# Output scaling of a delta-rule attention kernel: copied out of its bank by ScalarE, scaled by VectorE behind the block inversion

## What was changed

ScalarE copies the outputs from the bank into a tile `oc` behind the square, and the bank is free from then on. VectorE's `scale_outputs` reads `oc` and moves behind `lanes`, the inversion of the small diagonal blocks. GpSimd's squares of q move to the start of a body and its gating to the end of its work there; the gate gets two buffers. The stores go out in the body of the gating, into a scratch buffer with one plane more in front.

```diff
-        gate = sb("gate", [P, CB])
+        gate = sb("gate", [P, 2, CB])
+        oc = sb("oc", [P, CB])
...
             if lev == 0 and g == 1:
-                pe.wait_ge(S["t1"], it + 1)
+                pe.wait_ge(S["oc"], it + 1)
...
         act.activation(osq[:, :], o_ps, ACT.Square).then_inc(S["osq"], 1)
+        act.wait_ge(S["t1"], it + 1)
+        act.copy(oc[:, :], o_ps).then_inc(S["oc"], 1)
         silu(4, it + 2, u)
         silu(5, it + 2, u)
         act.wait_ge(S["qsq"], 2 * it + 1)
         silu(6, it + 2, u)
         act.wait_ge(S["rms"], it + 1)
+        act.wait_ge(S["og"], it + 2)
         act.activation(rt[:, :], rms_ps, ACT.Sqrt, bias=t["eps_rms"][:, :]).then_inc(S["rt"], 1)
...
     def scale_outputs(n):
+        dve.wait_ge(S["oc"], n + 1)
         dve.wait_ge(S["rt"], n + 1)
         dve.reciprocal(rt[:, :], rt[:, :]).then_inc(S["rr"], 1)
         dve.wait_ge(S["rr"], n + 1)
-        dve.tensor_tensor(rt[:, :], o_ps, rt[:, :], ALU.mult).then_inc(S["t1"], 1)
+        dve.tensor_tensor(rt[:, :], oc[:, :], rt[:, :], ALU.mult).then_inc(S["t1"], 1)
...
-        scale_outputs(it)
         conv(0, it + 2, h, c)
...
         lanes(it + 1)
+        scale_outputs(it)
...
     def body(it, u, h, c):                      # GpSimd
         pool.wait_ge(S["item"], it * NS + N0)
         make_gtri(it + 2)
-        pool.wait_ge(S["item_out"], it * NS + N0)
-        gate_outputs(it)
+        pool.wait_ge(S["oqs"], it + 1)
         pool.tensor_tensor(qsq[:, :].rearrange("p (b c) -> p b c", c=C), kq[:, u, :, R:], kq[:, u, :, R:],
                            ALU.mult).then_inc(S["qsq"], 1)
...
         pack(it + 1, 1 - u)
+        pool.wait_ge(S["item_out"], it * NS + N0)
+        gate_outputs(it, 1 - u)
         pool.wait_ge(S["osq"], it + 1)
```

More of the change, by code:

```diff
@@ L55, in build @@
         h_dram = nc.dram_tensor("h_dram", [N, D], F32, kind="Internal").ap()
-        o_dram = nc.dram_tensor("o_dram", [H, P, B, T], F32, kind="Internal").ap()
+        o_dram = nc.dram_tensor("o_dram", [H + 1, P, B, T], F32, kind="Internal").ap()
         xe_dram = nc.dram_tensor("xe_dram", [TRASH + N, D], F32, kind="Internal").ap()
@@ L445, in attention @@
             "t1", "sn", "y", "xo", "silu", "osq", "oqs", "rt", "gtri", "qm", "diag", "qsq",
-            "og", "stored", "passed", "sp_passed", "gate", "ud", "ul", "lane", "lanes", "zd", "zc", "zl", "p2l", "yl", "upc", "pad", "gpad")}
+            "og", "stored", "passed", "sp_passed", "gate", "ud", "ul", "lane", "lanes", "zd", "zc", "zl", "p2l", "yl", "upc", "pad", "gpad", "oc")}
         S["w"], S["wc"], S["wg"] = head["loaded"], head["loaded_c"], head["loaded_g"]
@@ L475, in _, with store @@
         def _(sp):
-            def store(h, c, it):
-                sp.wait_ge(S["og"], it + 2)
+            def store(h, c, n):
+                sp.wait_ge(S["og"], n + 2)
                 sp.sem_inc(S["sp_passed"], 1)
@@ L520, in inverses_in @@
                         sp.dma_start(yc[rows, :, qs], blk[:, :, 1, :]).then_inc(S["zl"], 16)
-            sp.sem_inc(S["stored"], 32)
+            sp.sem_inc(S["stored"], 16)
             blocks_out(0, 0)
@@ L542, in _ @@
                     inverses_in(it + 1)
-                    store(h, c, it)
+                    store(h if c == 0 else h + 1, (c - 1) % NC_, it)
+            store(H, NC_ - 1, IT)
             sp.wait_ge(S["stored"], 16 * (IT + 2))
@@ L703, in body @@
                 updates(3)
-                pe.wait_ge(S["oqs"], it + 1)
+                pe.wait_ge(S["oqs"], it + 2)
                 pe.matmul(rms_ps, t["one_d"][:, :], osq[:, :], start=True, stop=True).then_inc(S["rms"], 1)
@@ L742, in item @@
                     act.wait_ge(S["og"], it + 1)
-                    ins = act.activation(gate[:, :], bank, ACT.Silu)
+                    ins = act.activation(gate[:, u, :], bank, ACT.Silu)
                 elif kind == "kn":
@@ L974, in _ @@
             dve.memset(kd[R:, :, :], 0.0).then_inc(S["pad"], 1)
-            dve.memset(o_ps, 0.0)
+            dve.memset(oc[:, :], 0.0).then_inc(S["oc"], 1)
             dve.memset(rt[:, :], 1.0).then_inc(S["rt"], 1)
@@ L1056, in pack, with gate_outputs @@
                                  lo_hi(up[0:R, v, :, 0:R], 0, 1)).then_inc(S["upc"], 1)
-            def gate_outputs(n):
+            def gate_outputs(n, v):
                 pool.wait_ge(S["stored"], 16 * (n + 1))
                 pool.wait_ge(S["t1"], n + 1)
-                pool.tensor_tensor(og[:, :], rt[:, :], gate[:, :], ALU.mult).then_inc(S["og"], 1)
+                pool.tensor_tensor(og[:, :], rt[:, :], gate[:, v, :], ALU.mult).then_inc(S["og"], 1)
             pool.memset(gtri[:, :, :], 0.0).then_inc(S["gpad"], 1)
             pool.wait_ge(S["gpad"], 1)
+            pool.sem_inc(S["oqs"], 1)
             make_gtri(0)
@@ L1067, in _ @@
             pool.memset(yc[:, :, :], 0.0).then_inc(S["zc"], 1)
-            pool.memset(gate[:, :], 0.0).then_inc(S["gate"], 1)
+            pool.memset(gate[:, :, :], 0.0).then_inc(S["og"], 1)
             mask_q(0)
@@ L1074, in _ @@
             mask_q(1)
-            pool.wait_ge(S["gate"], 1)
+            pool.wait_ge(S["og"], 1)
             def body(it, u, h, c):
@@ L1100, in _ @@
             pool.wait_ge(S["item_out"], IT * NS + N0)
-            gate_outputs(IT)
+            gate_outputs(IT, 1)
 def load_expert(sp, a, e, u):
@@ L1185, in load @@
                 for hh in range(H):
-                    src = o_dram[hh].rearrange("p (g b) t -> p g (b t)", b=GT_ // T)
+                    src = o_dram[hh + 1].rearrange("p (g b) t -> p g (b t)", b=GT_ // T)
                     sp.dma_start(o_in[:, u, hh, :], src[:, bass.ds(g, 1), :].rearrange(
```

## The program it belongs to

```python
def step(S, inp):
    qt, kt, vt, bt, gt = inp
    S = S * jnp.exp(gt)[..., None, None]
    for i in range(nh):
        ki, vi, bi = (kt[:, :, i], vt[:, :, i], bt[:, :, i])
        kS = jnp.einsum('bhd,bhde->bhe', ki, S)
        S = S + bi[..., None, None] * (ki[..., None] * (vi - kS)[:, :, None, :])
    o = jnp.einsum('bhd,bhde->bhe', qt, S)
    return (S, o)
...
gate = (x @ Wg).reshape(b, t, h, dv)
o = o * jax.lax.rsqrt(jnp.mean(o * o, -1, keepdims=True) + 1e-05) * rms_weight
o = o * jax.nn.silu(gate)
return o.reshape(b, t, h * dv) @ Wo
```

## Baseline

| | |
|---|---|
| median of 3 runs | 4763.12 us (4759.19 to 4767.49) |
| the profiled execution: time, span | 4759.15 us, 4754.6 us |
| PE busy | 4164.6 us (88%) |
| DVE busy | 3279.5 us (69%) |
| ACT busy | 2680.5 us (56%) |
| POOL busy | 881.3 us (19%) |
| L862 reciprocal, 128x512 | x65, 3343 ns each |
| L1061 gating on POOL, 128x512 | x65, 1607 ns each |
| L855 convolution step, 128x512 | x1386, 822 ns each |
| L739 ScalarE copy from PSUM, 128x512 | x462, 593 ns each |

### Profiler output for the unedited kernel

How to read it: one execution, slowest core, us unless ns; L and a number is a source line. 1 busy time by engine, 2 the same in 40 slices (tenths; PEclk the granted TensorE clock), 3 DMA queues, 4 the chain that set the end, 5 groups by cost and what they waited for, 6 DMA issues and landing times. The chain is left out here.

```text
span 4754.6 us, 89274 instructions
## 1 busy us (share of the span) xinstructions
PE 4164.6 (88%) x31444; PEld 3297.0 (69%) x31444; DVE 3279.5 (69%) x7394; ACT 2680.5 (56%) x5359; POOL 881.3 (19%) x715
## 2 busy tenths in 40 slices
PE   2699999999999999999999999999999999797994
PEld 1477777777777777777777777777777777685773
DVE  5877777777777777777777777777777777642111
ACT  2566666666666666666666666666666666522220
POOL 3111111111111111111111111111111111121003
PEclk8799999999999999999999999999999999998997
DMA  4000100010001100010001000100010001153222
GB/s 136 5 13 13 20 13 11 12 20 14 13 13 19 15 13 12 11 21 14 13 12 20 12 12 13 20 14 12 12 19 14 13 13 20 35 175 100 79 90 84
DMA packets 496328, 138.81 MB, mean 29 GB/s; under 512 B 419873, under 2 KB 480801, under 8 KB 495361
## 3 DMA queue, kind: packets, MB, share of 16 engines
q1 hardware_dynamic: 484992, 114.09, 11.7%
q0 software_dynamic: 4608, 12.59, 0.8%
q10 hardware_dynamic: 6272, 6.29, 0.4%
HBM read 76.17 MB, written 56.32 MB: 28 GB/s over the span
## 5 line engine op out<-in xcount | busy, mean ns | idle before, releaser
L855 DVE SCALAR_TENSOR_TENSOR cv<-raw,cw,cv 128x512 f32<-128x512 f32 x1386 | 1132.8, 822 | 34.1 <-ACT cv L740 1.4
L568 PE MATMUL pj<-xnT,w_h 128*128 128x512 f32 x1848 | 882.9, 607 | 120.0 <-ACT cv L740 105.5
L739 ACT COPY raw<-pj 128x512 f32<-128x512 f32 x462 | 273.9, 593 | 756.9 <-PE pj L568 756.8
L568 PEld LDWEIGHTS pj<-xnT,w_h 128*128 128x128 f32 x1848 | 320.9, 190 | 416.1 <-issue 254.1
L1021 DVE SCALAR_TENSOR_TENSOR xs<-tb,sm,xs 96x128 f32<-96x128 f32 x512 | 138.0, 339 | 549.6 <-PE tb L665 549.6
L752 ACT ACTIVATE xs<-pj,sm 96x128 f32<-96x128 f32 x1024 | 287.4, 364 | 196.1 <-PE pj L572 196.1
L1049 POOL TENSOR_TENSOR edx<-edx,qmask 96x512 f32<-96x512 f32 x66 | 83.6, 1267 | 1512.5 <-ACT edx L725 1483.5
L748 ACT ACTIVATE kd<-pj,sm 96x128 f32<-96x128 f32 x1024 | 288.1, 364 | 87.8 <-PE pj L572 87.8
L740 ACT ACTIVATE cv<-pj,cw 128x512 f32<-128x512 f32 x462 | 317.5, 687 | 0.0
L568 PE MATMUL pj<-xnT,w_g 128*128 128x512 f32 x256 | 187.0, 872 | 114.8 <-ACT edx L725 114.8
L1061 POOL TENSOR_TENSOR og<-rt,gate 128x512 f32<-128x512 f32 x65 | 104.4, 1607 | 975.1 <-ACT cv L740 713.2
(11 more groups left out here) (282 smaller groups left out, 9205.8 us busy)
## 6 DMA issues: line engine op xcount, KB each, us to landing
o_dram<-og SPq DMA_DIRECT2D x64, 256.0 KB, 3.5
o_in<-o_dram SPq DMA_DIRECT2D x64, 256.0 KB, 4.9
zd_dram<-zl SPq DMA_DIRECT2D x65, 144.0 KB, 2.2
ud_dram<-up SPq DMA_DIRECT2D x520, 9.0 KB
zt<-zd_dram SPq DMA_DIRECT2D x520, 9.0 KB
w1s<-in_L_ffn_w SPq DMA_DIRECT2D x8, 1024.0 KB, 6.4
w2s<-in_L_ffn_w SPq DMA_DIRECT2D x8, 1024.0 KB, 9.9
w_h<-in_w_heads SPq DMA_DIRECT2D x9, 896.0 KB, 5.0
```

Source lines behind the costliest of these rows:

```text
L568: mm = pe.matmul(bank, w, src, start=(h2 == 0), stop=(h2 == KD_ - 1))
L739: act.copy(raw[:, tile, :, CS - 1:], bank)
L855: dve.scalar_tensor_tensor(out=cv[:, tile, :, :], in0=raw[:, tile, :, i:i + C], scalar=cw[:, tile, i:i + 1], in1=cv[:, tile, :, :], op0=AL ...
```

## Forecast, written ahead of the run

TensorE was taken to bound the kernel inside the loop. From 4763 us, minus 87 for the wait, plus 35 for the copy and 6 for GpSimd's new places, gave 4717 us, range 4682 to 4748.

## Timing with the edit

New time over old: 0.9742, so faster.

The changed kernel takes 4638.41 us (median of 4 runs, 4635.8 to 4644.56) against 4761.15 us, a ratio of 0.9742 with the interval 0.9725 to 0.9759: 122.7 us less, where 46 were forecast.

A forecast was written before the change was run, and what follows sets the result against it.

The forecast's parts named there:

- TensorE was said to stop once in a body: Inside the loop: TensorE bounds the kernel and stops once per body, the first inversion product waiting for VectorE's masked copy.
- the price of the copy: ScalarE, ahead of the last three silus: a 128x512 copy with hardly any slack gives back 0.55 us a body, 35 us.
- The wait was priced: First inversion product behind VectorE's masked copy: 1.36 us a body, 64 x 1.36 = 87 us saved.
- 6 us were allowed: GpSimd's squares beside VectorE's system building and its gating beside the residuals: 0.1 us a body, 6 us lost.
- The wait goes away: Behind the block inversion: reciprocal and multiply fit VectorE's 8.6 us idle; their removal, 3.35 us alone, exceeds the 1.44 us wait.
- VectorE's own scaling: Before the masked copy: VectorE is late because it runs reciprocal (3.35 us), multiply and tile 0's convolution after building the system.
- The stated way to a slower kernel: At the residuals: gating slows them by 1.55 us; with the copy 0.74 us a body slower, 4810 us; slower 0.08.

## Looking back

### Why the prediction was right in direction and too small

The main cause of the outcome is the one that was forecast: TensorE no longer waits for VectorE's masked copy between the first and the second inversion product. That stretch fell from 343.6 to 244.9 us over the 64 bodies, 98.7 of the 122.7 us. The rest is for the most part TensorE's clock, which falls to half in 28 bodies instead of 43, less 12.4 us for ScalarE's copy.

The forecast was 46 us less, 77 short. The step that failed most is that TensorE was said to stop once in a body, and its clock had no term in the sum: 38.5 us. The second is the price of the copy, put at 35 us, which measured 12.4. The wait was priced 12 us too low, and 6 us were allowed for a loss that did not come.

- The wait goes away, because the reciprocal and the multiply fit into VectorE's idle time behind the block inversion: right. That idle time fell from 8.6 to 4.3 us a body, and TensorE's wait has no row any more. With the scaling alone put back in front of the convolution the kernel took 4732.9 us.
- The wait was priced at 1.36 us a body, 87 us: too small. That is what TensorE's product waited. The weight load in front of it waited 66.2 us over 41 bodies, or 1.61 us each, 103 us for 64. Without the wait the next weights are loaded while the product before still runs (in the changed kernel one such load starts at 2006.35 us, and the product before it ends at 2006.62), so the load's own time goes too. The stretch shrank by 5.44 - 3.83 = 1.61 us in the usual body, and by 98.7 us in all. The rows, from the waits of the kernel before, 1000 to 3500 us (waiter, releaser, total us, times, longest):

```profile
PE pj L568 <- ACT edx L725: 71.7, 40, 1.8
PE pj L568 <- ACT cv L740: 67.6, 82, 1.2
...
PEld wa_ L648 <- DVE p L1002: 66.2, 41, 2.0
```

- VectorE's own scaling was named as what made the wait, and GpSimd's gating as what ran beside the convolution. The runs show two contributors that are needed together. Building the next system and the scaling take VectorE almost exactly to the point of need, and GpSimd's gating and squares then slowed the convolution behind them, from 2.31 to 3.86 us. With the scaling in its old place and GpSimd kept out of the whole stretch, only 5.9 us of the wait were left (4659.2 us); with the scaling moved and the squares beside the convolution, none was (4637.4 us). Either remedy takes away nearly all of it.
- The copy was to give back 0.55 us a body, 35 us: it gave back 12.4. The step that failed is that a weight load 0.5 us later makes the product as much later. Before, the load of the first weights ran ahead during the sum of squares and then waited for it; the delay used up that slack first. The product came 1.10 instead of 0.96 us behind the start of the sum, and its group took 1.11 instead of 1.04 us. With the copy moved behind the last silu the stretch was as short as before the change, 11.7 us less in sum.
- 6 us were allowed for GpSimd's work in its new places: nothing was lost there. The squares do disturb VectorE at the start of a body (one operation on the convolution's input went from 0.40 to 1.20 us), but VectorE then still waits 0.82 us for the first inversion product. The stated way to a slower kernel, the gating slowing the residuals by 1.55 us, did not happen: they took 2.15 us for eight beside it. They read one operand from PSUM. The Trainium skill, "GPSIMD Engine Reference", section Specifications, says that GpSimd's SBUF interfaces are shared with VectorE, with contention for VectorE instructions in a two-port mode or with two SBUF inputs. The trace agrees for two inputs: the convolution, with two SBUF inputs, slowed to 3.86 us, and the residuals did not slow. The operation that went from 0.40 to 1.20 us has a single SBUF input; the trace does not show in which mode it ran.
- TensorE was said to stop once in a body. It stops at other places too, as the rows above show: in front of the gate's projection (L568 behind L725) 1.79 us a body, more than the wait that was priced. Behind that idle time the granted clock in many bodies was 0.50 (1.2 instead of 2.4 GHz), and the body 1.7 us longer. The stretch from the second inversion product to the sum of squares lost 38.5 us. Of these, 4.8 are 0.08 us in every body: the first group of the second inversion product takes 1.48 us, and 1.56 when it comes behind the wait. The other 33.7 are half clock. Some 8 of them lay behind the removed wait itself, where 4 bodies of the kernel before lost over 1 us. The other 26 lay at the projection, whose idle time the change did not touch; that they went was not foreseen by any step, and for the forecast it is luck. The higher clock is not an accident of the profiled executions: the mean granted clock was 0.966 to 0.968 in all four executions of the changed kernel and 0.958 to 0.963 in those of the kernel before.
- That the half clock comes from the idle time was tested by filling it. With the idle time in front of the projection filled with two needless products, the changed kernel had no body with the half clock and took 4596.3 us. In the kernel before, the same filling cost time, 4802.8 us, because the clock then fell in 34 bodies behind the wait for the masked copy. The two filled kernels differ by the whole change; that it is the wait, and not another part of it, is read from where the falls lie. So the wait that the change removes is also a place behind which the clock can fall, and once it is gone, one such place is left. The Trainium skill, "TensorE: Matmul & The Clock Gate", section What's actually happening, says that the clock gate is set by how busy TensorE has been recently; the runs agree, in that the falls came behind idle time, and those at the projection went in both kernels when it was filled (28 and 43 bodies to none).

With the terms as measured the sum is 4761 - 99 + 12 - 38 = 4636 us, against 4638.4. That it comes so close is in part luck: the terms are from one execution of each kernel, and in these what lies ahead of the first inversion product and behind the last sum of squares took 10.4 us more after the change (835.8 against 825.4 us), so that their spans differ by 114.5 us.

What stays open is which bodies get the half clock. In the changed kernel the number went from 28 to 19 when bodies became 0.2 us shorter through the copy's place, and to 49 when the wait returned at about half its length; the runs show no rule for it. It differs between executions of one kernel too: with the scaling alone put back, ten of them took 4723.7 to 4752.4 us at mean granted clocks of 0.962 down to 0.954. Why some falls last twice or four times as long in the filled kernel before isn't settled either.

### What to carry to other kernels

Price a wait of TensorE by the idle time of its weight load, not of its product, and the delay of a weight load by what the product behind it feels: loads run ahead, and the slack of that is used up first. Where GpSimd works beside VectorE, look whether the VectorE instructions there read an operand from PSUM before counting its work as free or as a loss: here those that read SBUF alone slowed, also with a single input (0.40 to 1.20 us), and the residuals, with one operand in PSUM, did not. When a wait like the 1.4 us here goes from a busy stream of TensorE, look for half-clock stretches behind it and behind the other idle places, and count how many bodies have them in both kernels. Filling the idle place with work shows what they cost, as long as no other idle place is left for the clock to fall behind.

### What the runs showed of the hardware that was not expected

- Half-clock stretches came behind idle times of 1.44 and 1.8 us in some bodies and not in others, in a stream that is otherwise busy; one such stretch cost 1.7 us as a rule, and 6.5 us in five bodies of the kernel before with its idle time filled (at most 46.85 against 40.32 us from the second inversion product to the sum of squares).
- Two needless products of TensorE in the idle place in front of the gate's projection, 1.75 us of work a body, made one kernel 42 us faster and another 39 us slower.
- The contention goes both ways: GpSimd's gating took 1.61 us beside the convolution and 1.27 us beside the residuals, its first square of q 1.48 us beside the convolution and 1.03 us at the start of a body.
